# A second slot for the gated feed-forward's input in a six-layer local-attention stage, with the layers' inner loop unrolled from two passes to four

## The chip, the cores and the metric

The kernel runs on one core of a Trainium2 chip. The metric is the device time of one execution in microseconds, lower is better; it is given as the median of several executions. A profile is the record of one execution.

## The reference

The input x is 64 sequences of 64 tokens with 128 features; ctx has the same shape. Four blocks follow one another, each adding to x:

```python
x = x + tanh(g_xattn[0]) * L0_xattn(layernorm(x), ctx, ctx)      # 16 heads, 128 memory slots
x = x + tanh(g_ffn[0])   * L0_ffn(layernorm(x))                  # the stage of this case
x = x + tanh(g_xattn[1]) * L1_xattn(ctx, layernorm(x))
x = x + tanh(g_ffn[1])   * L1_ffn(layernorm(x))                  # 8 experts, top 2, and 2 shared
```

L0_ffn is itself six layers deep, and each layer is a windowed attention and a gated feed-forward, both on a shifted copy of the running tensor:

```python
for i in range(6):
    x = attn_layer(shift_tokens(x), Wqkv[i], q_scale[i], k_scale[i], Wo[i]) + x   # 16 heads of 64, window 32
    x = ffn_layer(shift_tokens(x), ln_g[i], ln_b[i], W1[i], b1[i], W2[i], b2[i]) + x
# ffn_layer: xn = layernorm(x)*g + b;  a, gate = split(xn @ W1 + b1);  (a * gelu(gate)) @ W2 + b2
```

shift_tokens takes the second half of the features from the token before, inside each sequence. No sequence looks at another.

## The kernel before

All arithmetic of this stage is in float32. The 4096 tokens are 32 tiles of 128 (NT = 32, two sequences each). The running tensor of the stage is Y, resident in SBUF as [128, 32, 128]. The feed-forward works on rounds of FT = 2 tiles, so a layer has NF = 16 rounds, and the stage has 192 tiles and 96 rounds.

Each of the five engines (SyncE for transfers, GpSimd, ScalarE, VectorE, TensorE) has its own program, and they are kept in step by semaphores alone. `past(eng, name, count)` waits until a counter has reached a count. Every engine runs the same sequence of passes through `all_layers` (L343). A pass takes in one new tile and carries four tiles at different stages (LAGS = 4): n is loaded and turned, a is projected to q, k and v, b is scored, c is multiplied with its values and leaves through Wo. An odd pass also carries a round x (normalised, turned, written to f_xcT) and a round y (second matrix, residual); an even pass carries a round h (first matrix, gelu, gate). Round g is x in pass 2g+5, h in pass 2g+6, y in pass 2g+7.

The tiles that carry a round from one engine to the next are these:

- xsf, the shifted copy of two tiles of Y. SyncE loads it in `ffn_round` (L484), VectorE normalises it into fxn (L1191). It has two slots.
- f_xcT (L194), the normalised round turned to features by tokens. ScalarE writes it (L879) from what TensorE turned at L1684; TensorE reads it in `hidden(j)` (L1623, matmuls at L1635). It has one slot.
- hT, the gated hidden units. VectorE writes it in `gated(j)` (L1141, L1149), TensorE reads it at L1674. It has two slots.

A `Tile` has a counter g, a position t in the layer, a slot par, and `half`, the turn of that slot. For tiles par is j % 2; for rounds the helpers are called with slots = 1, so a round's par is always 0, and the second slots of xsf and hT are allocated but not used.

Code is laid out as follows. `known` writes the first eight passes of the stage and the last eight. Between them is a loop over layers (L367), whose body is an inner loop (`inside`, L360) over the passes 8 to 31 of the layer and then the first eight passes of the next layer written one after another, since those hold the waits for new weights. The last layer has an inner loop of its own. The body of an inner loop holds two passes and runs (32 - 8) / 2 = 12 times a layer.

The waits which the change touches say, with g the round:

- L487: SyncE loads xsf once f_xn has counted g rounds (and, before it, once the residuals d_res of its two tiles are written);
- L878: ScalarE writes f_xcT once f_h has counted g * 3, which is when the round before has left `hidden`;
- L1148: VectorE writes the first part of hT once f_y has counted g, which is when the round before has gone through the second matrix.

Names used below: PE is TensorE, PEld its loads of weights, DVE VectorE, ACT ScalarE, POOL GpSimd, SP SyncE; a q behind a name is the engine's queue of instructions.

Of the kernel before, what the change touches and what calls it, by code (L numbers as in the profile page):

```python
# [5 lines left out]
P = 128  # L6
B, S, D = 64, 64, 128
BT = P // S
NT = B // BT
# [6 lines left out]
FI = int(D * 4 * 2 / 3)  # L16
FBLK = [(0, P), (P, P), (2 * P, FI - 2 * P)]
FT = 2
NF = NT // FT
# [12 lines left out]
ACT = mybir.ActivationFunctionType  # L32
# [16 lines left out]
def build(nc, x, ctx, g_xattn, g_ffn, wq_w, wq_b, wk_w, wk_b, wv_w, wv_b, mk, mv, wo_w, wo_b,  # L49
# [3 lines left out]
    with ExitStack() as stack:  # L53
        def sb(name, shape, dt=F32):
            return stack.enter_context(nc.sbuf_tensor(name, shape, dt))
# [3 lines left out]
        def sem(name):  # L59
            if name not in sems:  # L60
                sems[name] = stack.enter_context(nc.semaphore(name))
            return sems[name]
# [26 lines left out]
        def n_st(i):  # L89
            return st[:, 16 + i, :]  # L90
# [31 lines left out]
        fw1 = sb("fw1", [P, 2 * FI])  # L122
        fw2 = sb("fw2", [P, 3, D])
        fg = sb("fg", [P, 2])
# [31 lines left out]
        pt_ = stack.enter_context(nc.psum_tensor("turn", [P, 512], F32))  # L156
# [34 lines left out]

        f_hid = [po[0], po[1], po[0]]
        f_hidden = sb("f_hidden", [P, 3, FT * P])
        f_xcT = sb("f_xcT", [P, FT * P])  # L194

        xd = x.rearrange("b s d -> (b s) d").rearrange("(i p) d -> p i d", p=P)
        cd = ctx.rearrange("b s d -> (b s) d").rearrange("(i p) d -> p i d", p=P)
# [76 lines left out]
        def past_waits(eng, name):  # L274

            eng.sem_inc(sem(name), 1)
# [45 lines left out]
        LAGS, ROUND_LAGS, SEAM = 4, 5, 8  # L322
# [20 lines left out]
        def all_layers(eng, body):  # L343
            tiles, rounds = DEPTH * NT, DEPTH * NF

            def known(k, **more):
                def one(j, n, m, slots):
                    return Tile(j, j % m, j % slots, j // slots) if 0 <= j < n else None
                body(Pass([one(k - i, tiles, NT, 2) for i in range(LAGS)], [one(k // 2 - i, rounds, NF, 1) for i in range(ROUND_LAGS)],
                          k % 2, in_po=min(max(k - 3, 0), tiles), **more))  # L350

            def moving(l, p, i, **more):
                def one(j, m, slots):
                    k = 2 * m // NT
                    return Tile(l * m + j + k * i, (j + k * i) if p < NT else j % m, j % slots, l * (m // slots) + (j // slots) + (k // slots) * i)
                c = one(p - 3, NT, 2)
                body(Pass([one(p - q, NT, 2) for q in range(LAGS)], [one(p // 2 - q, NF, 1) for q in range(ROUND_LAGS)],
                          p % 2, in_po=c.g, **more))

            def inside(l, last):  # L360
                with eng.Fori(0, (NT - SEAM) // 2) as i:
                    for p in range(SEAM, SEAM + 2):
                        moving(l, p, i, last=last)

            for k in range(SEAM):
                known(k, at=k, layer=0)
            with eng.Fori(0, DEPTH - 1) as l:  # L367
                inside(l, False)
                for p in range(SEAM):
                    moving(l, NT + p, 0, at=p, layer=l + 1)  # L370
            inside(DEPTH - 1, True)
            for k in range(tiles, tiles + SEAM):
                known(k, last=True)
# [6 lines left out]
        def past(eng, name, count):  # L380

            eng.wait_ge(sem(name), count + START)
# [3 lines left out]
        def _(sp):  # L386
# [83 lines left out]
            def shifted(dst, src, name):  # L470

                sp.dma_start(dst[:, :, 0:64], src[:, :, 0:64]).then_inc(sem(name), 16)
                for bb in range(BT):
                    r = bb * S
                    sp.dma_start(dst[r + 1:r + S, :, 64:D], src[r:r + S - 1, :, 64:D]).then_inc(sem(name), 16)
# [8 lines left out]
            def ffn_round(g, r, par):  # L484
                past(sp, "d_res", g * FT + FT)
                past_waits(sp, "went_on")
                past(sp, "f_xn", g)  # L487
                past_waits(sp, "went_on")
                shifted(xsf[:, par, :, :], Y[:, bass.ds(r * FT, FT), :], "f_in%d" % par)

# [240 lines left out]
        def _(act):  # L731
# [54 lines left out]
            def step(p):  # L786
                n, a, b, c = p.n, p.a, p.b, p.c
# [38 lines left out]
                def exps(p):  # L826
                    if b:
                        past(act, "d_sub", b.g * 2 + (p + 1))
                        nc.scalar.activation(e[:, p, :], e[:, p, :], ACT.Exp).then_inc(sem("d_e"), 1)  # L829
# [43 lines left out]
                x = p.odd_round(2)  # L873
                if x:
                    if p.begins(5):
                        act.wait_ge(sem("fg_in"), p.layer * 32 + 32)
                    past(act, "f_xnT", x.g + 1)
                    past(act, "f_h", x.g * 3)  # L878
                    nc.scalar.activation(f_xcT[:, :], pt_[:, 0:2 * P], ACT.Identity, scale=fg[:, 0:1], bias=fg[:, 1:2]).then_inc(sem("f_xT"), 1)  # L879
                exps(0)  # L880
                values(0)
                exps(1)
# [59 lines left out]
            for i, some in enumerate(TURN4):  # L942
                act.wait_ge(sem("w_T"), i + 1)
                for j, (k, ex) in enumerate(some):
                    last = nc.scalar.copy(expert_T(k, ex), w_turn[i % 2][:, j * P:j * P + P])
# [20 lines left out]
        def _(dve):  # L966
# [112 lines left out]
            def step(p):  # L1079
                a, b, c = p.a, p.b, p.c  # L1080
                h, x = p.even_round(3), p.odd_round(2)

                if p.begins(1):
# [3 lines left out]
                    for w, (cn, sn) in enumerate((("qcos", "qsin"), ("kcos", "ksin"))):  # L1087
# [3 lines left out]
                        last = nc.vector.scalar_tensor_tensor(rs_[:, w, 32:64], const(sn)[:, 32:64], temper, qs[:, w, 0:32], ALU.mult, ALU.mult)  # L1091
# [49 lines left out]
                def gated(j):  # L1141
                    if h:
                        if j == 0 and p.begins(6):
                            dve.wait_ge(sem("up_in"), p.layer * 112 + 112)
                        m = FBLK[j][1]
                        past(dve, "f_gl", h.g * 3 + (j + 1))
                        if j == 0:
                            past(dve, "f_y", h.g)  # L1148
                        nc.vector.scalar_tensor_tensor(hT[0:m, h.par, j, :], f_hid[j][0:m, 256:512], fb1[0:m, 0, j:j + 1], f_hidden[0:m, j, :], ALU.add, ALU.mult).then_inc(sem("f_hT"), 1)  # L1149

                rope(0)
# [2 lines left out]
                if z:  # L1154
# [3 lines left out]
                    for i in range(FT):  # L1158
                        last = nc.vector.bn_aggr(dif[:, 16 + 2 * i:18 + 2 * i], n_st(i))
# [3 lines left out]
                if x:  # L1163
                    dve.wait_ge(sem("f_in%d" % x.par), x.half * 48 + 48)
                    past_waits(dve, "went_on")
                    for i in range(FT):
                        last = nc.vector.bn_stats(st[:, i, :], xsf[:, x.par, i, :])
# [3 lines left out]
                if x:  # L1171
# [3 lines left out]
                    for i in range(FT):  # L1175
                        last = nc.vector.bn_aggr(dif[:, 2 * i:2 * i + 2], st[:, i, :])
# [10 lines left out]
                if x:  # L1187
                    past(dve, "f_rstd", x.g + 1)
                    past(dve, "f_xnT", x.g)
                    for i in range(FT):  # L1190
                        last = nc.vector.tensor_scalar(fxn[:, 128 * i:128 * i + 128], xsf[:, x.par, i, :], dif[:, 2 * i:2 * i + 1], rstd[:, i:i + 1], ALU.subtract, ALU.mult)  # L1191
# [18 lines left out]
                if v:  # L1210
                    past(dve, "z_x", v.t * 2 + 2)
                    past_waits(dve, "went_on")
                    for i in range(FT):
                        last = nc.vector.bn_stats(n_st(i), X[:, v.t * FT + i, :])
                    last.then_inc(sem("norm_st"), 1)
                if z:
                    past(dve, "norm_nr", z.t * 2 + (2 * NT + 2))
                    for i in range(FT):
                        last = nc.vector.tensor_scalar(Y[:, z.t * FT + i, :], X[:, z.t * FT + i, :], n_mean(i), n_rstd(i), ALU.subtract, ALU.mult)
# [111 lines left out]
            prob, chosen, rank, one = r_buf[0], r_buf[1], r_buf[2], r_buf[3]  # L1331
# [63 lines left out]
        def _(pe):  # L1395
            mm = nc.tensor.matmul
            head_start(pe, "l_T", "l_pj", "l_s", "l_T1", "l_T2", "l_P1", "l_P2", "l_oT", "l_pr", "l_gr", "x_T", "x_ch", "x_s", "x_t", "x_pv", "x_wo", "d_xT", "d_ch", "d_vp", "d_tt", "d_s", "d_pt", "d_pv", "d_wo", "f_h", "f_y", "f_xnT")
            pe.wait_ge(s_ld, NLOAD)
            for i in range(2):
                if i:  # L1400
                    pe.wait_ge(sem("mk_c"), i)
                for j in range(4):
                    last = nc.tensor.transpose(pt_[:, j * P:j * P + P], mkn[:, (4 * i + j) * P:(4 * i + j + 1) * P], ident)
# [125 lines left out]
            def step(p):  # L1529
                n, a, b, c = p.n, p.a, p.b, p.c  # L1530
                h, x, y = p.even_round(3), p.odd_round(2), p.odd_round(3)
# [91 lines left out]
                def hidden(j):  # L1623
                    if h:
                        o, m = FBLK[j]
                        if j == 0:
                            past(pe, "f_xT", h.g + 1)
                            if p.begins(6):
                                pe.wait_ge(sem("up_in"), p.layer * 112 + 112)
                        if j < 2:  # L1630
                            past(pe, "d_oc", p.in_po * 2 + (j - 1))
                        else:
                            past(pe, "f_hT", h.g * 3 + 1)
                        for k in (1, 0):
                            last = mm(f_hid[j][0:m, (1 - k) * 256:(1 - k) * 256 + 256], fw1[:, k * FI + o:k * FI + o + m], f_xcT[:, :], start=True, stop=True)  # L1635
                        last.then_inc(sem("f_h"), 1)

                chunk(0)
# [21 lines left out]
                if y:  # L1660
# [10 lines left out]
                    for i in range(FT):  # L1671
                        for j, (o, m) in enumerate(FBLK):
                            k = m + (j == 2)
                            last = mm(pp[:, i * D:i * D + D], hT[0:k, y.par, j, i * P:i * P + P], fw2[0:k, j, :], start=(j == 0), stop=(j == 2))  # L1674
                    last.then_inc(sem("f_y"), 1)
                values(0)
                if x:
# [5 lines left out]
                    for i in range(FT):  # L1683
                        last = nc.tensor.transpose(pt_[:, i * P:i * P + P], fxn[:, i * P:i * P + P], ident)  # L1684
                    last.then_inc(sem("f_xnT"), 1)
                values(1)
                if c:
# [9 lines left out]
                    for k in range(HP):  # L1697
                        last = mm(pp[:, 0:D], oT[:, k, :], wo[:, k, :], start=(k == 0), stop=(k == HP - 1))  # L1698
# [90 lines left out]
            for i, some in enumerate(TURN4):  # L1789
                if i >= 2:  # L1790
                    pe.wait_ge(sem("w_c"), i - 1)
                for j, (k, ex) in enumerate(some):
                    last = nc.tensor.transpose(w_turn[i % 2][:, j * P:j * P + P], expert_natural(k, ex), ident)
# [16 lines left out]
            for i in range(8):  # L1810
# [3 lines left out]
                for j in range(4):  # L1814
                    last = nc.tensor.transpose(r_turn[i % 4][:, j * P:j * P + P], Y[:, 4 * i + j, :], ident)
# [89 lines left out]
```

## Time and profile before

| | |
|---|---|
| time before, median of 3 executions | 4327.69 us (4326.52 to 4334.09) |
| the profiled execution, as timed | 4334.09 us |
| its span in the profile | 4332.1 us |
| TensorE, matmuls | 4143.6 us busy, 96% |
| VectorE | 3517.0 us, 81% |
| GpSimd | 2862.6 us, 66% |
| ScalarE | 2835.9 us, 65% |

The six layers of this stage lie between about 730 and 3690 us of the span. Busy shares are of the whole span. Matmuls are pipelined and their ends are modelled, so a busy TensorE is not one at its peak. Idle time of an engine is listed with what ended it; "issue" means that nothing the profile shows was waited for. The granted clock is the share of TensorE's full clock.

### The profile page before, as it was taken

The numbers are of one execution on the slowest core, as the hardware profiler recorded it, in microseconds if no ns is written. First come the engines' busy times: TensorE is split into PE (matmuls) and PEld (weight loads), VectorE is DVE, ScalarE is ACT, GpSimd is POOL, SyncE is SP. The second block draws the span as 40 slices with busy tenths as digits, with TensorE's granted clock in tenths as the row PEclk, the third lists the DMA queues.
The fourth block names the chain that finished last, engine by engine and source line by source line (L and its number), as shares of the span: only waits on it lengthen the run. The fifth ranks groups of instructions, "written<-read, shape, count | busy, mean of one in ns | idle before, by whom it ended". The sixth has DMA issues, their size and how long they took to land.

```text
span 4332.1 us, 149193 instructions
## 1 busy us (share of the span) xinstructions
PE 4143.6 (96%) x51751; PEld 2895.4 (67%) x51751; DVE 3517.0 (81%) x7208; ACT 2835.9 (65%) x6406; POOL 2862.6 (66%) x3633
## 2 busy tenths in 40 slices
PE   5999998999999999999999999999999999788799
PEld 4777775666666666666666666666666666566665
DVE  4666667899889888889888998889989998577566
ACT  2555555777777777777777777777777777455322
POOL 2333336888778887788877887788878887455200
PEclk9999999999999999999999999999999999778699
DMA  2000010000000001000010001000010000000000
GB/s 88 6 7 6 7 30 22 8 10 9 24 20 10 7 10 32 13 7 10 18 26 9 9 8 30 15 8 9 9 35 10 8 9 6 19 12 12 2 10 10
DMA packets 162228, 64.86 MB, mean 15 GB/s; under 512 B 121556, under 2 KB 156128, under 8 KB 162016
## 3 DMA queue, kind: packets, MB, share of 16 engines
q1 hardware_dynamic: 162016, 62.05, 5.7%
q8 instruction: 131, 2.15, 0.2%
q14 instruction: 81, 0.66, 0.1%
HBM read 26.54 MB, written 2.10 MB: 7 GB/s over the span
## 4 chain that ended last, share of the span: by engine, by line
PE 87%; issue 5%; DVE 3%; POOL 3%; SPq 1%; ACT 1%; DMA 0%; DVEq 0%; POOLq 0%; ACTq 0%
PE pj L1543 15%; PE pp L1698 9%; PE pj L1550 8%; PE po L1635 6%; PE po L1618 5%; PE sc L1589 5%; PE pp L1573 4%; PE pp L1602 4%; PE turn L1573 4%; PE pp L1674 3%; PE pj L1481 3%; PE pp L1439 3%; PE po L1454 2%; PE sc L1833 2%; PE pj L1473 2%
## 5 line engine op out<-in xcount | busy, mean ns | idle before, releaser
L1543 PE MATMUL pj<-wqkv,xcT 128*128 128x512 f32 x1536 | 807.5, 608 | 30.4 <-DVE big L1109 18.7
L633 POOL TENSOR_TENSOR qn<-qn,big 128x512 f32<-128x512 f32 x384 | 489.5, 1275 | 285.7 <-DVE big L1109 285.7
L794 ACT ACTIVATE big<-pj 128x512 f32<-128x512 f32 x768 | 465.1, 606 | 159.8 <-PE pj L1543 147.1
L1109 DVE TENSOR_TENSOR big<-pj,ropes 128x512 f32<-128x512 f32 x768 | 522.2, 680 | 0.0
L1115 DVE TENSOR_REDUCE ss<-big 128x8 f32<-128x512 f32 x768 | 515.5, 672 | 3.7 <-ACT big L794 3.7
L633 POOL TENSOR_TENSOR big<-big 128x512 f32<-128x512 f32 x384 | 485.2, 1274 | 18.5 <-DVE big L1109 18.4
L1698 PEld LDWEIGHTS pp<-wo,oT 128*128 128x128 f32 x3072 | 357.3, 191 | 156.1 <-issue 84.2
L628 POOL TENSOR_TENSOR e<-e,rc 128x512 f32<-128x512 f32 x384 | 400.2, 1042 | 63.3 <-DVE rc L1139 63.2
L622 POOL TENSOR_TENSOR qn<-qn,ny 128x512 f32<-128x512 f32 x384 | 396.3, 1043 | 7.5
L622 POOL TENSOR_TENSOR big<-big,ny 128x512 f32<-128x512 f32 x384 | 396.3, 1043 | 7.5
L1698 PE MATMUL pp<-wo,oT 128*128 128x128 f32 x3072 | 393.9, 281 | 1.6 <-ACT oT L817 1.2
L1550 PE MATMUL pj<-wqkv,xcT 128*64 128x512 f32 x1536 | 394.7, 614 | 0.6 <-DVE big L1109 0.6
L1108 DVE TENSOR_TENSOR qn<-pj,ropec 128x512 f32<-128x512 f32 x384 | 261.6, 681 | 128.0 <-PE pp L1573 90.6
L829 ACT ACTIVATE e<-e 128x512 f32<-128x512 f32 x384 | 242.0, 630 | 124.8 <-DVE e L1128 124.4
L1121 DVE TENSOR_REDUCE mx<-sc 128x8 f32<-128x512 f32 x384 | 261.9, 682 | 52.4 <-PE sc L1589 52.4
L1635 PE MATMUL po<-f_xcT,fw 128*128 128x256 f32 (+1 forms) x1152 | 300.0, 384 | 1.5 <-DVE hT L1149 0.8
L1108 DVE TENSOR_TENSOR big<-pj,ropec 128x512 f32<-128x512 f32 x384 | 262.6, 684 | 43.3 <-PE pp L1573 39.4
L1128 DVE TENSOR_TENSOR e<-sc,mx 128x512 f32<-128x512 f32 x384 | 265.6, 692 | 36.3
L1635 PEld LDWEIGHTS po<-f_xcT,fw 128*128 128x128 f32 (+1 forms) x1152 | 203.4, 180 | 115.7 <-issue 90.9
L1543 PEld LDWEIGHTS pj<-wqkv,xcT 128*128 128x128 f32 x1536 | 233.1, 192 | 46.5 <-DVE big L1109 21.2
L1133 DVE TENSOR_REDUCE sm<-e 128x8 f32<-128x512 f32 x384 | 259.3, 675 | 0.0
L599 POOL TENSOR_TENSOR e<-e,x_rc 128x384 f32<-128x384 f32 x128 | 105.7, 826 | 228.1 <-DVE x_rc L1025 228.1
(324 smaller groups left out, 9902.9 us busy)
## 6 DMA issues: line engine op xcount, KB each, us to landing
wqkv<-in_L_ffn_Wqkv SPq DMA_DIRECT2D x18, 512.0 KB, 3.5
xsd<-Y SPq DMA_DIRECT2D x192, 32.0 KB
xsd<-Y SPq DMA_DIRECT2D x384, 15.8 KB
xsf<-Y SPq DMA_DIRECT2D x96, 64.0 KB
xsf<-Y SPq DMA_DIRECT2D x192, 31.5 KB
xsx<-Y SPq DMA_DIRECT2D x64, 64.0 KB, 1.8
xsx<-CT SPq DMA_DIRECT2D x64, 64.0 KB, 1.9
wo<-in_L_ffn_Wo SPq DMA_DIRECT2D x6, 512.0 KB, 4.4
```

Of the source, the lines that this page charges most:

```text
L622: nc.gpsimd.tensor_tensor(uv, uv, bc(ny[:, tile.par, 8 * i:8 * i + 8], DK), ALU.mult).then_inc(sem("d_un"), 1)
L628: nc.gpsimd.tensor_tensor(ev, ev, bc(rc[:, p, 0:8], S), ALU.mult).then_inc(sem("d_pr"), 1)
L633: nc.gpsimd.tensor_tensor(U[a.par][i], U[a.par][i], t2b[i % 2], ALU.add).then_inc(sem("d_add"), 1)
L794: nc.scalar.activation(sqb[i % 2], pj[i % 2][:, :], ACT.Square).then_inc(sem("d_sq"), 1)
L1108: nc.vector.tensor_tensor(t1v, pv, cos, ALU.mult)
L1109: nc.vector.tensor_tensor(t2v, swapped, sin, ALU.mult).then_inc(sem("d_r"), 1)
L1115: nc.vector.tensor_reduce(ss[:, i, :], sqb[i % 2].rearrange("p (h d) -> p h d", d=DK), AX, ALU.add).then_inc(sem("d_ss"), 1)
L1543: mm(pj[i % 2][:, :], xcT[:, a.par, :], wqkv[:, i * 512:i * 512 + 512], start=True, stop=True).then_inc(sem("d_ch"), 1)
L1550: last = mm(pj[bb][a2 * 64:a2 * 64 + 64, :].rearrange("p (q c) -> p q c", c=2 * DK), xcT[:, a.par, bb * 64:bb * 64 + 64], wv[:, a2], start ...
L1573: last = nc.tensor.transpose(bank[:, j * P:j * P + P], U[b.par][i][:, j * P:j * P + P], ident)
L1635: last = mm(f_hid[j][0:m, (1 - k) * 256:(1 - k) * 256 + 256], fw1[:, k * FI + o:k * FI + o + m], f_xcT[:, :], start=True, stop=True)
L1698: last = mm(pp[:, 0:D], oT[:, k, :], wo[:, k, :], start=(k == 0), stop=(k == HP - 1))
```

## The change

f_xcT gets a second slot. The helpers of `all_layers` lose their argument for slots: rounds, like tiles, now alternate between two slots, so the second slots of xsf, hT and f_xcT come into use. Each of the three waits above is relaxed by one round. As a body of two passes holds only one round, the body of the inner loop now holds four passes, and the loop runs 6 times a layer instead of 12.

```diff
-        f_xcT = sb("f_xcT", [P, FT * P])
+        f_xcT = sb("f_xcT", [P, 2, FT * P])
...
             def known(k, **more):
-                def one(j, n, m, slots):
-                    return Tile(j, j % m, j % slots, j // slots) if 0 <= j < n else None
-                body(Pass([one(k - i, tiles, NT, 2) for i in range(LAGS)], [one(k // 2 - i, rounds, NF, 1) for i in range(ROUND_LAGS)],
+                def one(j, n, m):
+                    return Tile(j, j % m, j % 2, j // 2) if 0 <= j < n else None
+                body(Pass([one(k - i, tiles, NT) for i in range(LAGS)], [one(k // 2 - i, rounds, NF) for i in range(ROUND_LAGS)],
                           k % 2, in_po=min(max(k - 3, 0), tiles), **more))
 
             def moving(l, p, i, **more):
-                def one(j, m, slots):
-                    k = 2 * m // NT
-                    return Tile(l * m + j + k * i, (j + k * i) if p < NT else j % m, j % slots, l * (m // slots) + (j // slots) + (k // slots) * i)
-                c = one(p - 3, NT, 2)
-                body(Pass([one(p - q, NT, 2) for q in range(LAGS)], [one(p // 2 - q, NF, 1) for q in range(ROUND_LAGS)],
+                def one(j, m, k):
+                    return Tile(l * m + j + k * i, (j + k * i) if p < NT else j % m, j % 2, l * (m // 2) + (j // 2) + (k // 2) * i)
+                c = one(p - 3, NT, 4)
+                body(Pass([one(p - q, NT, 4) for q in range(LAGS)], [one(p // 2 - q, NF, 2) for q in range(ROUND_LAGS)],
                           p % 2, in_po=c.g, **more))
 
             def inside(l, last):
-                with eng.Fori(0, (NT - SEAM) // 2) as i:
-                    for p in range(SEAM, SEAM + 2):
+                with eng.Fori(0, (NT - SEAM) // 4) as i:
+                    for p in range(SEAM, SEAM + 4):
                         moving(l, p, i, last=last)
...
             def ffn_round(g, r, par):
...
-                past(sp, "f_xn", g)
+                past(sp, "f_xn", g - 1)
...
-                    past(act, "f_h", x.g * 3)
-                    nc.scalar.activation(f_xcT[:, :], pt_[:, 0:2 * P], ACT.Identity, scale=fg[:, 0:1], bias=fg[:, 1:2]).then_inc(sem("f_xT"), 1)
+                    past(act, "f_h", x.g * 3 - 3)
+                    nc.scalar.activation(f_xcT[:, x.par, :], pt_[:, 0:2 * P], ACT.Identity, scale=fg[:, 0:1], bias=fg[:, 1:2]).then_inc(sem("f_xT"), 1)
...
-                            past(dve, "f_y", h.g)
+                            past(dve, "f_y", h.g - 1)
...
-                            last = mm(f_hid[j][0:m, (1 - k) * 256:(1 - k) * 256 + 256], fw1[:, k * FI + o:k * FI + o + m], f_xcT[:, :], start=True, stop=True)
+                            last = mm(f_hid[j][0:m, (1 - k) * 256:(1 - k) * 256 + 256], fw1[:, k * FI + o:k * FI + o + m], f_xcT[:, h.par, :], start=True, stop=True)
```

## Rows read from the trace of the kernel before

**Rows 1.** The page: span, PE's busy time, and its queue of instruction transfers.
```profile
span 4332.1 us, 149193 instructions
...
PE 4143.6 (96%) x51751; PEld 2895.4 (67%) x51751; DVE 3517.0 (81%) x7208; ACT 2835.9 (65%) x6406; POOL 2862.6 (66%) x3633
...
q8 instruction: 131, 2.15, 0.2%
```

**Rows 2.** The page: the chain that ended last, by engine.
```profile
PE 87%; issue 5%; DVE 3%; POOL 3%; SPq 1%; ACT 1%; DMA 0%; DVEq 0%; POOLq 0%; ACTq 0%
```

**Rows 3.** Stretches: length, busy us (instructions) of PE, PEld, DVE, ACT, POOL, clock, DMA.
```profile
1029.75:1060.20 30.45, 30.45 (x401) 20.81 (x402) 27.39 (x54) 23.50 (x49) 24.84 (x31) 1.00 0.04 9
...
188.60:227.90 39.30, 39.30 (x550) 30.34 (x549) 25.72 (x63) 20.08 (x80) 14.61 (x21) 1.00 0.02 7
...
1660.00:1776.00 116.00, 112.37 (x1538) 76.39 (x1538) 102.93 (x200) 85.58 (x177) 89.77 (x109) 0.99 0.12 30
```

**Rows 4.** Line L1650 on PE in 2000:2036 and in 3258:3295, first and last start.
```profile
L1650 PE MATMUL turn<-K,xsd x3: 272/273/273, 2003.2 to 2033.6; 128*128 128x128 f32 x3
...
L1650 PE MATMUL turn<-K,xsd x3: 273/273/273, 3263.8 to 3294.2; 128*128 128x128 f32 x3
```

**Rows 5.** Timeline 2000 to 2050, seven instructions; start and length in us.
```profile
2005.03 1.03 PE L1635 MATMUL po<-f_xcT,fw 128*85 128x256 f32 x4
...
2023.48 1.60 PE L1674 MATMUL pp<-fw,hT 128*128 128x128 f32 x12
...
2024.00 1.84 DVE L1191 TENSOR_SCALAR fxn<-xsf,dif,rstd 128x128 f32<-128x128 f32 x2
...
2026.59 0.56 ACT L879 ACTIVATE f_xcT<-turn,fg 128x256 f32<-128x256 f32 x1 [1.70 <-PE turn L1684]
...
2033.97 0.47 DVE L1149 SCALAR_TENSOR_TENSOR hT<-po,fb,f_hidden 128x256 f32<-128x256 f32 x1
...
2044.99 0.29 DVE L1206 TENSOR_TENSOR Y<-pp,Y 128x128 f32 x1 [0.20 <-PE pp L1698]
...
2045.63 0.71 SPq L472 DMA_DIRECT2D xsf<-Y  x1
```

**Rows 6.** Lines L361 (inner loop) and L367 (outer loop): PE's branches, ns min/median/max.
```profile
L361 PEldq COMPARE_BRANCH  x72: 83/215/242, 816.7 to 3641.3; - x72
...
L367 PEldq COMPARE_BRANCH  x5: 83/3937/4052, 1281.6 to 3274.5; - x5
```

**Rows 7.** DMA in 1320:1650 (two rows), in 110:620 (two rows), in 1660:1776.
```profile
DMA packets 12010, 2.80 MB, mean 8 GB/s; under 512 B 12010, under 2 KB 12010, under 8 KB 12010
...
q1 hardware_dynamic: 12010, 2.80, 3.9%
...
DMA packets 10801, 6.05 MB, mean 12 GB/s; under 512 B 2522, under 2 KB 10288, under 8 KB 10800
...
q14 instruction: 1, 0.01, 0.0%
...
q8 instruction: 12, 0.20, 0.7%
```

**Rows 8.** Timeline after the first outer jump: ACT, PE, and PE later.
```profile
1286.09 1.28 ACT L840 ACT_TABLE_LOAD   x1 [2.03 <-issue]
...
1286.11 1.12 PE L1543 MATMUL pj<-wqkv,xcT 128*128 128x512 f32 x2 [2.55 <-issue]
...
1298.43 0.50 PE L1589 MATMUL sc<-kT,big 64*64 64x64 f32 x18 [0.79 <-issue]
```

**Rows 9.** L1650 around the first and the fourth outer jump; the stretch after the second.
```profile
L1650 PE MATMUL turn<-K,xsd x3: 272/272/273, 1270.9 to 1305.2; 128*128 128x128 f32 x3
...
L1650 PE MATMUL turn<-K,xsd x3: 273/273/273, 2764.7 to 2801.0; 128*128 128x128 f32 x3
...
1782.76:1787.20 4.44, 4.44 (x15) 3.33 (x16) 1.88 (x3) 1.92 (x3) 2.46 (x3) 0.62 0.03 7
```

**Rows 10.** PE's waits over the whole span: the one for fxn.
```profile
PE turn L1684 <- DVE fxn L1191: 6.0, 4, 5.1
```

## The prediction

> **What bounds the kernel now.** I read the page first: TensorE (PE) is busy 4143.6 of 4332.1 us, and the profile counts 131 transfers of instructions of 16.4 KB (2.15 MB / 131) on one queue [rows 1]. The chain that ended last is 87% PE and 5% issue, with no DMA worth a percent [rows 2]. So a change can only act through PE: by taking a stall from it, or by giving it one. Next the table of stretches, which shows the inner loop of a layer as one repeated thing: in 30.45 us, two passes, PE is busy all 30.45 us, with 401 matmuls and as many weight loads, at the full granted clock, while DVE has 3 us to spare and ACT and POOL more [rows 3]. Then the one matmul that each pass issues once, L1650. It starts at 2003.2 and again two passes later at 2033.6: 30.4 us. Where the outer loop of layers ends and falls through instead of jumping, from 3263.8 to 3294.2, two passes also take 30.4 us [rows 4]. That is the number that everything below is compared with.
>
> **The second slot and the three relaxed waits.** In each case the question is whether the old wait ever ended last. f_xcT: the last matmuls that read the old round (L1635, 85 rows) start at 2005.03 and are over at 2006.06; ACT overwrites the tile at 2026.59, released by PE's L1684. The old wait had been met for 20.5 us. hT: L1674, its reader, is over at 2025.08; the next round's first gated product is at 2033.97, 8.9 us later. xsf: DVE writes the residual at 2044.99 to 2045.28 and SP starts the shifted load at 2045.63, 0.35 us behind it; the wait for f_xn asks for the round before, whose fxn DVE had begun to write at 2024.00, and had long been met when the residual came [rows 5]. The residual still sets the load. So the three relaxations give 0 us, and there is no cover that hides a cost: no instruction is added or taken away by them, every wait is still issued. The second f_xcT slot only moves an address.
>
> **The loop that is twice as long.** Double slots need the parity of a round, so the inner loop now holds four passes and runs 6 times a layer instead of 12. That takes away 36 branches in all. A taken one is 215 ns on PE's queue [rows 6], but PE has matmuls queued over it: rows 3 has no idle microsecond with a back-edge inside, and rows 4 has 30.4 us both with the branch taken and without. If they were all exposed they would be 36 x 0.215 = 7.7 us; I take 0.
>
> What it adds is code in one loop body. PE gets its code by transfers. In 1320 to 1650 all 12,010 packets are the kernel's own: eleven rounds of the two-pass loop fetch nothing. In 110 to 620 the longer loop of the first attention is as quiet: one packet of 10,801 is not the kernel's, and it is of the other queue. In 1660 to 1776, straight code, there are 12 [rows 7]. In that last stretch PE ran 1538 matmuls and 1538 loads: 3076 / 12 = 256 per packet. The quiet loop of the first attention has 550 + 549 = 1099 per round [rows 3]. In packets: two passes are 800 / 256 = 3.1, the first attention's loop is 4.3, and four passes will be 1600 / 256 = 6.3 (a little over, with waits and register work). The outer body, ten passes, is 4000 / 256 = 15.6.
>
> The 4.3 come back in 0.215 us, the 15.6 do not: the outer branch takes 3.94 us at the median, 83 ns only where it falls through [rows 6]. At that jump PE starts again at 1286.11 after 2.55 us without work, put down to issue, and 12 us later PE runs dry again for 0.79 us in the middle of the 64 x 64 products, where the next packet is late [rows 8]. Whether 6.3 packets are kept is what decides this change, and no PE loop of the trace lies between 4.3 and 15.6. The nearest evidence is on the other engines. ACT loses its outer body and POOL keeps its own: ACT waited 2.03 us for issue at the same jump [rows 8], POOL ran on. Their bodies are five times the counts of two passes [rows 3]: ACT 5 x 48 = 240 lost, POOL 5 x 31 = 155 kept, a ratio of 1.55. On PE the new body is 6.3 / 4.3 = 1.46 times the largest seen kept. Besides, a body rarely begins at a packet's edge: 6.3 packets of code lie across 7 or 8. So I take it that the start of the body is gone at every back-edge. The bodies of ACT (96), DVE (108) and POOL (62) stay below POOL's 155 and are kept.
>
> The Trainium skill (Runtime: NRT & Kernel Launch, Instruction fetch mechanics) says that PE's instruction memory is 128 KiB, 2048 instructions, filled in 16 KiB blocks. An estimate from that page: 8 blocks are all there is, and 7 or 8 of code with one ahead are one too many, so the page's size speaks against this change. The same section also speaks of only two lines, with a fetch at each branch out of them; the trace disagrees, with 3.1 and 4.3 packets coming back in 215 ns.
>
> **The price of one lost body.** Two passes around the outer jump last from 1270.9 to 1305.2, 34.3 us, then 36.3, 36.0 and 36.3 in the next three layers (the first and the last of the four stand in [rows 9]): 3.9, 5.9, 5.6 and 5.9 over 30.4, mean 5.3 us. The first has the idle 2.55 us and the 0.79 us. The later ones add the clock: after the pause, in 1782.76 to 1787.20, the granted clock is 0.62 of full against 1.00 in the loop, so part of it is at 1.2 GHz instead of 2.4 [rows 9]. ACT's and DVE's lost code lies inside PE's pause and costs no more, since PE's own branch ends last; so I use 5.3 us for a pause of PE alone too. A four-pass body fetched anew has twice the packets, and so one more place where dense 64 x 64 products can outrun the fetch: 0.8 us.
>
> Sum: six rounds a layer give 5 taken back-edges, 30 in six layers. 30 x 5.3 = 159 us; 30 x 0.8 = 24 us; relaxed waits 0; removed branches 0. Together +183 us on the profiled execution's 4332.1 us span (4334.1 us as timed, which is the slowest of the three runs; the median is 4327.7). On the median: 4327.7 + 183 = **4511 us**.
>
> **Bounds.** Low: only the idle is paid, 30 x 2.55 = 77, so 4404. High: 5.9 for each and two dry places at 0.8: 30 x 7.5 = 225, so 4553. A lost or doubled detail of the layers' straight code is within 5 us.
>
> **Rivals.**
> 1. *The body is kept.* Then nothing is left of the change, 4328 us. For it: the largest loop seen kept is 4.3 packets and nothing seen lost is under 15.6, so 6.3 is nearer the kept side. Against it: the 1.55 of ACT to POOL.
> 2. *Only the first packet is lost.* The others are still there, so no dry place later: the idle 2.55 and, three times in four, some 2 us of low clock: 30 x (2.55 + 1.5) = 122, so 4449 us. It is inside the range.
> 3. *Faster: fewer back-edges.* The mechanism is the branch of 215 ns at the end of each second pass, now each fourth. It decides if the body is kept and PE's queue did run out at the branch: at most 7.7 us, 4320 us. Against it is the full 30.45 of PE in rows 3.
> 4. *The slots do help at the seams of the layers*, where weights load and the rhythm breaks. PE waited only 6.0 us in all for fxn [rows 10], so at most that is there, 4322 us; it goes with rival 3.
>
> **Chances.** Body lost and fetched anew 0.66; only its first packet lost 0.14; kept, nothing seen 0.16; kept with 3 or 4 showing 0.04. A measurement of this kernel can tell about 0.2%, 9 us, from no change; so slower 0.80, same 0.16, faster 0.04. The range is the two slower cases with their bounds, rounded: 4400 to 4560 us. It leaves out the other 0.20.
>
> **What would show it.** If right: PE's branch at L361 appears 36 times and mostly lasts near 3.9 us instead of 0.215; instruction packets of 16 KB rise from 131 to some 131 + 30 x 7 = 340 and now fall inside the inner loop; PE's first L1543 of every fourth pass has some 2.6 us of idle put down to issue, 34 times instead of 4; four passes last near 67 us instead of 60.9; ACT's write of f_xcT and DVE's of hT stay where they were relative to PE. If wrong: L361 still near 0.215 us and no packets in the loop. Wrong in size: the low clock after each pause absent, or present after all.

## The result, and the profile after

The changed kernel takes 4435.42 us (median of 4 runs, 4428.71 to 4443.62); the kernel before, run beside it, 4329.7 us. The ratio is 1.0244, with a 95% interval of 1.0222 to 1.0266: 106 us slower. The profiled execution was timed at 4433.17 us.

The page of the changed kernel, first its span and the engines, then the two queues of instruction transfers (packets, MB, share):

```profile
span 4431.3 us, 147857 instructions
...
PE 4164.6 (94%) x51751; PEld 2901.7 (65%) x51751; DVE 3525.9 (80%) x7208; ACT 2841.5 (64%) x6406; POOL 2869.7 (65%) x3633
...
q8 instruction: 393, 6.44, 0.6%
q14 instruction: 93, 0.76, 0.1%
```

The same number of matmuls, loads and other operations is run as in [rows 1], 1336 instructions fewer in all, and three times as many transfers of code on TensorE's queue: 393 against 131. That is 262 more in 36 rounds. In the inner loop there is now code on the move where [rows 7] had none.

The branches of TensorE at the inner and the outer loop (count, then ns min/median/max), the lines that answer to [rows 6]:

```profile
L360 PEldq COMPARE_BRANCH  x36: 83/3626/3983, 847.3 to 3752.5; - x36
...
L366 PEldq COMPARE_BRANCH  x5: 79/3532/3732, 1299.8 to 3377.2; - x5
```

The inner branch now lasts what the outer one does. And the two longest entries of its waits put down to issue (us in total, times, longest), over the whole span:

```profile
PE pj L1542 <- issue: 66.3, 31, 2.4
...
PE sc L1588 <- issue: 27.1, 40, 1.1
```

The same two lines in the kernel before:

```profile
PE pj L1543 <- issue: 10.3, 4, 2.7
PE sc L1589 <- issue: 8.9, 12, 1.1
```

So 27 pauses were added ahead of a first projection, and 28 short ones in the 64 x 64 products. One of the 27, on the timeline, with the ACT operation beside it:

```profile
1041.58 2.05 PE L1697 MATMUL pp<-wo,oT 128*128 128x128 f32 x16
...
1044.05 1.28 ACT L839 ACT_TABLE_LOAD   x1
...
1045.68 2.02 PE L1542 MATMUL pj<-wqkv,xcT 128*128 128x512 f32 x2 [2.05 <-issue]
...
1059.67 0.51 PE L1588 MATMUL sc<-kT,big 64*64 64x64 f32 x18 [0.77 <-issue]
```

The shape of [rows 8] is here again: a pause at the jump, and one 14 us later in the 64 x 64 products. The difference is ACT. In [rows 8] its table load stood behind 2.03 us of issue, like PE; here it has run at 1044.05, before PE comes back. ACT has kept its code here and PE has lost its own; on the other engines' queue of code there are only 12 more transfers in the whole kernel than before (93, q14 on the page, against 81).

The two passes around a long branch, by the single matmul L1649 of three passes in a row (first and last start), for the branch at 847.3 and that at 911.5:

```profile
L1649 PE MATMUL turn<-K,xsd x3: 272/273/273, 836.2 to 870.3; 128*128 128x128 f32 x3
...
L1649 PE MATMUL turn<-K,xsd x3: 272/272/272, 900.8 to 936.1; 128*128 128x128 f32 x3
```

And the stretch of 4.4 us after each pause (start and end, length, busy time and operations of PE, PEld, DVE, ACT and POOL, granted clock, DMA share, GB/s):

```profile
851.70:856.10 4.40, 4.40 (x24) 3.30 (x23) 2.44 (x5) 2.58 (x6) 2.78 (x3) 1.00 0.01 4
...
915.90:920.30 4.40, 4.40 (x15) 2.96 (x15) 1.88 (x3) 1.07 (x2) 2.62 (x3) 0.61 0.01 4
```

The two passes last 34.1 and 35.3 us together where [rows 4] has 30.4. After the second, part of the time is at 1.2 GHz instead of 2.4 (granted 0.61), and 15 matmuls are run where the other has 24. Over all 27 long branches of the inner loop, the same reading gives 18 without such a stretch, 3.5 us each, and 9 with one, 5.25 us each: together 110.4 us. The whole stage, from the first L1649 to the last, grew from 2941.5 to 3052.5 us, by 111.0 us. What else changed in it nearly cancels: the four long jumps of the outer loop took 2.6 us less than before, and small differences in the other passes come to some 3 us more. (The span grew by 99 us only, since the part of the kernel behind the stage, which was not changed, took 701.6 us in the execution before and 689.6 us in this one.)

The tiles of the round, at one crossing in the changed kernel, the rows that answer to [rows 5]:

```profile
1397.31 1.60 PE L1673 MATMUL pp<-fw,hT 128*128 128x128 f32 x12
...
1400.42 0.56 ACT L878 ACTIVATE f_xcT<-turn,fg 128x256 f32<-128x256 f32 x1 [1.71 <-PE turn L1683]
...
1407.78 0.48 DVE L1148 SCALAR_TENSOR_TENSOR hT<-po,fb,f_hidden 128x256 f32<-128x256 f32 x1
...
1418.81 0.29 DVE L1205 TENSOR_TENSOR Y<-pp,Y 128x128 f32 x1 [0.29 <-PE pp L1697]
1419.46 0.72 SPq L471 DMA_DIRECT2D xsf<-Y  x1
```

From L1673 to the write of f_xcT 3.11 us, as before (2023.48 to 2026.59); to the first gate 10.47 us against 10.49. The load of xsf starts 0.36 us behind the residual, against 0.35. None of the relaxed waits has let anything go earlier here.

### The profile page after: what moved, and what is told of

Same layout as the page of the kernel before. It is cut to its first block, busy times and chain, and to the rows that moved or that the text cites. A ratio compares the mean times of both kernels' runs of the same rounds, so it can differ in the third digit from the quotient of the medians.

```text
span 4431.3 us, 147857 instructions
## 1 busy us (share of the span) xinstructions
PE 4164.6 (94%) x51751; PEld 2901.7 (65%) x51751; DVE 3525.9 (80%) x7208; ACT 2841.5 (64%) x6406; POOL 2869.7 (65%) x3633
## 4 chain that ended last, share of the span: by engine, by line
PE 77%; DVE 9%; issue 8%; POOL 3%; ACT 1%; SPq 1%; DVEq 0%; ACTq 0%; POOLq 0%; DMA 0%
PE pj L1542 13%; PE pp L1697 7%; PE pj L1549 7%; PE po L1634 6%; PE po L1617 4%; PE sc L1588 4%; PE pp L1572 4%; PE turn L1572 3%; PE pp L1601 3%; PE pj L1480 3%; PE pp L1438 2%; PE pp L1673 2%; DVE big L1108 2%; PE po L1453 2%; PE sc L1832 2%
## 5 line engine op out<-in xcount | busy, mean ns | idle before, releaser
L1542 PE MATMUL pj<-wqkv,xcT 128*128 128x512 f32 x1536 | 817.2, 614 | 86.9 <-issue 66.3
L1588 PE MATMUL sc<-kT,big 64*64 64x64 f32 x12288 | 234.2, 222 | 27.2 <-issue 27.1
```

Of the source, the lines that this page charges most:

```text
L1542: mm(pj[i % 2][:, :], xcT[:, a.par, :], wqkv[:, i * 512:i * 512 + 512], start=True, stop=True).then_inc(sem("d_ch"), 1)
L1588: last = mm(sc[q, c0:c0 + S], qT[r, hp, q], kT[r, hp, q], start=False, stop=True, skip_group_check=True)
```

## The experiments

Times are medians; the ratio is to the kernel before, run in the same job on the same chip. A back-edge is a jump back to the start of the body of the inner loop; there are 30 with a body of four passes. "Stage" is the time from the first to the last of the 192 single matmuls of the passes in the profiled execution; before 2941.5 us.

**1. The body of four passes alone.** The kernel before, with

```diff
                 def one(j, m, slots):
-                    k = 2 * m // NT
+                    k = 4 * m // NT
...
-                with eng.Fori(0, (NT - SEAM) // 2) as i:
-                    for p in range(SEAM, SEAM + 2):
+                with eng.Fori(0, (NT - SEAM) // 4) as i:
+                    for p in range(SEAM, SEAM + 4):
```

> The body of four passes alone: one slot for the round, the three waits as before. Theory A (TensorE's code of the inner loop no longer stays in its instruction memory, the slots are worth nothing): 4435 us like the changed kernel, 27 branches of over 3 us at the inner loop. Theory B (the second slots and the later waits shift the engines against one another and that costs): 4330 us, the branch at 0.215 us. Theory C (the slots do help and hide part of a larger loss by the code): over 4445 us.

4425.79 us, ratio 1.0224 (1.0203 to 1.0246). In its profile:

```profile
L361 PEldq COMPARE_BRANCH  x36: 76/3640/3979, 841.7 to 3739.1; - x36
```

```profile
q8 instruction: 393, 6.44, 0.6%
```

The first row is from the branches, the second from the page. There are 27 long branches and 393 transfers, as with the slots. The interval overlaps that of the whole change (from 1.0222), so a difference of some 0.2% between the two could not be told here. Theory A holds: the body does it, and no effect of the slots is seen; B and C fall.

**2. The body moved.** A body of 1701 instructions (the records of TensorE between two branches in the trace; two passes have 855) is 6.6 transfers of 256. Where it begins inside a transfer I worked out from the order of the compiled program, with the pause inside L1589 in [rows 8] as the mark of a transfer's end: 169 instructions in, so that it lies across 8 transfers and reaches 78 instructions into the eighth. Waits that are met, put where TensorE waits 37 us for the first loads, move it; two waits in the source became one instruction (110 more records for 220 waits).

```diff
+            for _ in range(220):
+                pe.wait_ge(sem("x_loaded"), 2 * 16)
             pe.wait_ge(s_ld, NLOAD)
```

> The changed kernel with 110 instructions more in front of TensorE's program, where it waits 37 us for the first loads anyway. They only move where the body of the loop begins within a transfer of 256 instructions: 1701 instructions that lay across 8 transfers should now lie across 7. Theory A1 (the memory holds 8 transfers, the eighth being the one fetched ahead): the 27 pauses are gone, 4325 to 4335 us. Theory A2 (a body of 1701 is too long wherever it begins): 4435 us. A rival that has nothing to do with code also says 4435 us.

4330.76 us, ratio 0.9996 (0.9982 to 1.0010), stage 2939.7 us. The whole loss is gone:

```profile
L360 PEldq COMPARE_BRANCH  x36: 76/215/243, 848.2 to 3640.7; - x36
```

```profile
q8 instruction: 147, 2.41, 0.2%
```

```profile
1029.75:1060.20 30.45, 30.45 (x403) 20.81 (x404) 27.39 (x54) 23.48 (x48) 24.82 (x30) 1.00 0.04 9
```

The branch is back at 215 ns, and the last row is the same stretch as the first of [rows 3], with the same 30.45 us of PE in 30.45. TensorE's work and the other engines' programs are those of the changed kernel.

**3. The control.** 107 waits instead of 220, 54 instructions.

```diff
-            for _ in range(220):
+            for _ in range(107):
```

> The same with 54 instructions more, after which the body still lies across 8 transfers. It is the control for the 110: if the added instructions themselves or some other shift did the work, this is faster too. Theory A1: 4435 us, 25 to 30 long branches. Otherwise: well under 4435 us.

4431.16 us, ratio 1.0235 (1.0209 to 1.0261). All 30 back-edges are long now, with 3.8 us each in the mean; the last layer too, of which the two rows show the branch in the changed kernel and here:

```profile
L360 PEldq COMPARE_BRANCH  x6: 83/239/3762, 3439.3 to 3752.5; - x6
```

```profile
L360 PEldq COMPARE_BRANCH  x6: 83/3683/3842, 3422.0 to 3744.8; - x6
```

So it is the place of the body that matters, not the added waits.

**4. The kernel before, moved by the same 110.** The edit of experiment 2 on the kernel before.

> The kernel before with the same 110 instructions in front. Theory A1: its body of 855 is kept wherever it begins, so 4330 us within 0.2%; against it the run with the changed kernel and 110 tells what the second slots and the later waits are worth once code is no matter: by my prediction 0 us.

4319.47 us, ratio 0.9975 (0.9962 to 0.9988). I expected no change; it is 0.25% faster. Its stage is 6.2 us shorter (2935.3), 6.1 us of that in the passes around the four jumps of the outer loop (15.1 us together instead of 21.2). The pauses in the 64 x 64 products, some of which lie in those passes, are 4.6 us instead of 8.9. Moving code moves those too. It is 11 us below experiment 2, whose stage is 4.4 us longer. But experiment 2 has another body; experiment 8, with that body and no slots, shows that this isn't the slots' price.

**5. A body of eight passes.** In the changed kernel

```diff
-                c = one(p - 3, NT, 4)
+                c = one(p - 3, NT, 8)
...
-                with eng.Fori(0, (NT - SEAM) // 4) as i:
-                    for p in range(SEAM, SEAM + 4):
+                with eng.Fori(0, (NT - SEAM) // 8) as i:
+                    for p in range(SEAM, SEAM + 8):
```

and the other steps of the helper likewise.

> The changed kernel with a body of eight passes: three rounds a layer, so 2 taken back-edges instead of 5. Theory P (the price is paid at the jump back to code that is gone): 12 jumps of 4.1 us, 49 us, 4375 to 4390 us. Theory F (the price is the fetching of code, which now happens for every pass, and not only at the jump): as dear as the changed kernel, 4435 us, since just as many transfers are made.

4399.06 us, ratio 1.0148 (1.0133 to 1.0162). Neither number. There are 12 long branches, with 3.5 us each, 42.0 us; but the stage is 67.5 us longer. Of the other 25 us some 12 are in pauses of the second of these rows:

```profile
PE pj L1542 <- issue: 32.4, 16, 2.5
PE sc L1588 <- issue: 29.6, 40, 1.1
```

The pauses in the dense 64 x 64 products are 29.6 us instead of 8.9; away from the jumps they are 16.3 us instead of 4.6. So code that runs straight and is fetched each time runs dry there too. Another 5 us are in TensorE's waits for ACT's kT (6.9 us away from the jumps instead of 1.5); why those grew, and where the last 8 us are, was not followed up. The jump is the larger part, the fetch costs something as well.

**6. A body of all 24 passes.** As experiment 5, with 24.

> A body of all 24 passes: the inner loop never jumps back. Theory P: nothing is left of the loss, 4325 to 4340 us (some pauses of under 1 us where the dense 64 x 64 products outrun the fetch may show). Theory F: 4435 us, with as many transfers of instructions as the changed kernel has.

4340.53 us, ratio 1.0014 (1.0002 to 1.0027), with 347 transfers (5.69 MB). These are almost as many as the changed kernel's 393, and the loss is 0.14% instead of 2.44%; in the profiled executions the stage is 17.0 us longer instead of 111.0. So the price is that of the jump (theory P), with the short pauses that it named on top (19.0 us in the 64 x 64 products away from the outer jumps instead of 4.6):

```profile
PE sc L1588 <- issue: 23.5, 36, 1.1
PE pj L1542 <- issue: 9.7, 4, 2.5
```

**7. The outer loop written out.** The kernel before, with

```diff
-            with eng.Fori(0, DEPTH - 1) as l:
+            for l in range(DEPTH - 1):
```

and the tests for the first layer, which looked at the type of l, looking at its value.

> The kernel before with its outer loop written out: the inner loops stay as they are, the four long jumps at the ends of layers are gone. By the rows of the kernel before these four cost 5.3 us each: 21 us less, 4310 us. If the pause at a layer's end has another reason (the weights): 4330 us.

4306.43 us, ratio 0.9939 (0.9926 to 0.9952), stage 24.6 us shorter. The pauses put down to issue ahead of L1543 are gone from the waits, so the weights were not their reason. The passes around the four jumps are 21.8 us shorter: the 5.3 us of each outer jump were right there. This is the lowest median of all the kernels.

**8. The moved body without the slots.** Experiment 1 with the 110 instructions of experiment 2.

> The body of four passes with one slot and the old waits, and 110 instructions in front: the changed kernel with 110 without its slots. If the second slots and the later waits are worth nothing: 4331 us, the same as with them (4330.8 us). If they cost or gain something where code is no matter, it shows here: over 0.2% either way.

4331.18 us, ratio 0.9995 (0.9986 to 1.0004), against 4330.76 us with slots. The slots and the three relaxed waits are worth nothing that can be measured: with kept code within some 0.1% (this experiment), with lost code within some 0.3% (experiment 1).

**9. Both gains together.** Experiment 7 with the 110 instructions.

> The outer loop written out and 110 instructions in front, on the kernel before. The first alone gave 0.9939 of the time before, the second alone 0.9975. If the two add up: 0.9914, 4296 us. If the 110 gain only because they move where packets end in the straight code of the old outer loop, they move them elsewhere here and give nothing certain: 4300 to 4312 us.

4308.62 us, ratio 0.9956 (0.9942 to 0.9969). They don't add up: it is no better than experiment 7 alone, whose interval it overlaps. The pauses in the 64 x 64 products are 14.8 us here against 7.4 us there. The gain of the 110 in experiment 4 did not carry over to this layout.

**10. How many transfers are kept.** The changed kernel with 380 waits, 190 instructions, so that the body reaches some 12 instructions into its eighth transfer.

> The changed kernel with 190 instructions in front: the body lies across 8 transfers again, but reaches only some 12 instructions into the eighth, where the one of 4435 us reaches 78 and the one of 54 more reaches 132. If the ninth transfer, fetched ahead on entering the eighth, is what throws out the first: mostly lost still, but perhaps not in every round, as in the last layer of the changed kernel (61 instructions deep, 2 of 5 jumps long): 4370 to 4440 us. If the eight alone are too many: 4435 us in every layer. If only what is deep in the eighth counts: 4331 us.

4359.29 us, ratio 1.0070 (1.0053 to 1.0086), below the 4370 to 4440 us of the theory it bears out, since fewer back-edges are long than expected: nine of the 30. Which ones can be read off the transfers. Three rounds one after another (910.4 to 970.2, 971.3 to 1037.5, 1037.7 to 1098.4), with the packets in each, those of the kernel's own transfers and those of code, where there are some:

```profile
q1 hardware_dynamic: 2236, 0.52, 4.0%
...
q1 hardware_dynamic: 2236, 0.52, 3.6%
q8 instruction: 8, 0.13, 0.8%
...
q1 hardware_dynamic: 2236, 0.52, 3.9%
```

And the branch that ends each of them:

```profile
L360 PEldq COMPARE_BRANCH  x1: 3871/3871/3871, 971.2 to 971.2; - x1
...
L360 PEldq COMPARE_BRANCH  x1: 225/225/225, 1037.6 to 1037.6; - x1
...
L360 PEldq COMPARE_BRANCH  x1: 4092/4092/4092, 1098.5 to 1098.5; - x1
```

The first stretch ends 1.0 us before its branch; one transfer follows in that microsecond, 0.47 us before the branch, and the branch is long. The round behind it fetches eight, and its branch is short: eight transfers of 256 are kept whole. The third fetches none up to 1098.4. One comes with its branch, 0.06 us after the branch begins, and one more than usual is counted in the round behind it; the branch is long. Through the whole stage, apart from the jumps of the outer loop, a long branch comes where the transfer behind the body was fetched just before or with it, and nowhere else; in the last layer it is never fetched, and all five back-edges are short. So TensorE's code memory holds 8 transfers here, 2048 instructions; the ninth, fetched ahead on the way into the eighth, throws out the first.

The waits move the ends of the transfers as reckoned. The short pause in the 64 x 64 products behind a long branch stands, mostly, 373 of TensorE's records after it in the changed kernel, 1599 after it in experiment 3 and 1207 after it here: 54 and 190 fewer, but for whole transfers of 256 (1599 = 373 - 54 + 5 x 256, 1207 = 373 - 190 + 4 x 256).

## Why the prediction was right or wrong

*The relaxed waits and the second slots, 0 us:* right, within what experiments 1 and 8 can tell, and the rows of the changed kernel show the same distances.

*The fewer branches, 0 us:* right. Experiment 2 has 36 branches instead of 72 and the same 30.45 us.

*The start of the body is gone at each back-edge, 30 times:* the mechanism was right, and it is now shown, not argued: the same engines' work is 4431 or 4331 us by where the body begins. But my reason was weaker than the truth. I took the length of the body as the question, and compared 1.46 with 1.55 from other engines. That 1.55 left out the instructions of the queues: by all records of the trace ACT's lost body is 464 and POOL's kept one 266, a ratio of 1.74, so the comparison spoke less for a loss than I took it to. And length alone didn't decide: at 1701 instructions both outcomes exist, by the ragged start, which I named only in passing. That it fell on the lost side was in part luck. By an estimate from experiments 2, 3 and 10, a body of 1701 lies across 8 transfers if it begins 92 or more of the 256 instructions in, which is 164 places of 256, and across 7 otherwise. The number was 27 and not 30, since in the last layer, which begins 17 instructions earlier within a transfer, 3 of 5 back-edges stayed short. The Trainium skill (Runtime: NRT & Kernel Launch, Instruction fetch mechanics) gives TensorE's instruction memory as 2048 instructions, refilled in blocks of 256; experiment 10 agrees to one block. The same section's two lines, with a fetch at a branch to code outside them, are not what these runs show: in experiment 10 a body across eight transfers jumps back in 0.225 us.

*5.3 us for each:* this term was mis-sized. It is 4.09 us in the mean of the 27 (110.4 / 27). I took the mean over four jumps of the outer loop, three of which were followed by the low clock. Of the new 27 only 9 were. Also the idle itself is 2.1 us (66.3 / 31, the four outer ones included) and not 2.55, and the branch 3.63 us and not 3.94. That PE is quicker when it fetches alone does not explain it: at the changed kernel's own outer jumps ACT waits too (1.84 us ahead of L839 at the first), and PE's branch lasts 3.53 us there. Why the outer jumps of the kernel before take longer stays open; experiment 4, where moved code shortens them from 21.2 to 15.1 us, shows that the place of the code has a part in it.

*0.8 us for one more dry place* (a pause where the 64 x 64 products outrun the fetch): wrong. There is one such pause a round, already in the 4.09, and none was added in these rounds: the two passes that hold the branch and that pause are followed by passes of 16.8 and 13.6 us, as before. What I had named does exist, but in longer bodies, as experiments 5 and 6 show.

*The sum:* 27 x 4.09 = 110 in place of 30 x 6.1 = 183. The time, 4435 us, lies in the range, between its lower end and the 4511 us that I gave; all three sizes, the count, the price and the dry place, erred to the same side. The signs came: transfers 393 for some 340, pauses ahead of the first projection 31 for 34, four passes 65 us for 67. Of the rivals, the second (only the first packet lost, 4449 us) was nearest in number and wrong in its mechanism: nine transfers are fetched in each round behind a long branch of the first five layers and eight in the last, not one.

*Rival 3, faster through the code:* not by the branches. Yet the kernel before did have something to gain in its code: 11 us by moving it (experiment 4) and 26 us by writing out the outer loop (experiment 7).

## What to carry to other kernels

Before a loop body is made longer, count its instructions on the engine that sets the time and the transfers across which they lie, one more for the one fetched ahead; if that is over 8 on TensorE, a back-edge can pay some 4 us, as here, and neither busy shares nor waits of the kernel before show it coming. Ask first whether the wait to be relaxed ever ended last: here each had been met for microseconds, so the change could only lose. And where a loop's jump back is long and the loop has few rounds, writing it out can pay at once: 0.6% here.

## What the runs showed that I had not expected

- Some hundred waits that do nothing, ahead of the work, change the time of a 4.3 ms kernel by 100 us (4431.16 with 54 instructions of them, 4330.76 with 110).
- The low clock follows some pauses and not others of the same length: 9 of 27, at 1.75 us each (5.25 against 3.5). What decides it was not tried.
- Straight code isn't free when fetched: 24 passes in one body have 23.5 us of pauses in the 64 x 64 products against 8.9, though the inner loop no longer jumps back.
